# A two-layer transformer kernel: value products of the last heads by token tile, two heads normalised on VectorE, transfers of the first attention in another order

### Which function is being tuned?

```python
# attention 1 (NH=32, NKV=8, HD=16)        # attention 2 (H=32, KV=8, HD=128) has in addition
q, k, v = x @ wq, x @ wk, x @ wv           # q = q * cos + _rotate_half(q) * sin, and k likewise
scores = jnp.where(causal, q @ k.T * SCALE, min)
attn = jax.nn.softmax(scores, axis=-1)
out = (attn @ v).reshape(b, s, NH * HD) @ wo
...
x = x + _L0_attn_ref(_layernorm(x, axis=-1), L0_attn_wq, L0_attn_wk, L0_attn_wv, L0_attn_wo)
x = x + 0.5 * _L0_ffn_ref(...)
x = x + 0.5 * _L1_ffn_ref(...)
x = x + _L1_attn_ref(_layernorm(x, axis=-1), L1_attn_wq, L1_attn_wk, L1_attn_wv, L1_attn_wo)
x = x + 0.5 * _L1_ffn_ref(...)
```

### Which lines change?

In the first attention ScalarE fetches a projection of queries ahead of the exponentials of the same step, and SyncE issues at every fourth step: the high part of the maxima, the outputs of a group (`send_out`), the low part of the maxima, the spread inverses; before, it was both parts of the maxima, the inverses, the outputs. In the second attention the value products of the last pair of heads are made tile by tile, each tile in a bank of its own (banks 4 and 5), with 18 matmuls in place of 12 over the same 3 x 1280 columns; ScalarE and VectorE split each tile's output as it ends. The probabilities of heads 30 and 31 are normalised by VectorE and not by ScalarE.

```diff
--- before.py
+++ after.py
@@ -1442,10 +1442,10 @@
                 self.maxima_hi(act, n // self.GROUP - 1)
             if m % self.GROUP == 2 and m > self.GROUP:
                 self.copy_out(act, m // self.GROUP - 1)
+            if n in self.TAKE_STEPS:
+                self.fetch(act, self.TAKE_STEPS[n])
             if m >= 0:
                 self.exponentials(act, m)
-            if n in self.TAKE_STEPS:
-                self.fetch(act, self.TAKE_STEPS[n])
             if n in self.SPLIT_STEPS:
                 self.split_hi(act, self.SPLIT_STEPS[n])
             if n == self.NEXT_WEIGHTS:
@@ -1568,12 +1568,12 @@
             sp.dma_start(pr.a_k2[rows, half, UKV * u:UKV * u + UKV, :].bitcast(F32),
                          part[32 * u:32 * u + 32, :].bitcast(F32)).then_inc(done, 16)
 
-    def spread_maxima(self, sp, g):
+    def spread_maxima(self, sp, g, parts=range(2)):
 
         pr, u, at = self.pr, g // 2, 2 * (g % 2)
         after(sp, self.m_in, 32 * g)
-        for part, turned in ((0, self.m_hi), (1, self.m_lo)):
-            sp.wait_ge(turned, g + 1)
+        for part in parts:
+            sp.wait_ge((self.m_hi, self.m_lo)[part], g + 1)
             row = 3 * HD0 + part
             sp.dma_start(pr.a_q2[u][row::P // 2, at:at + 2, :].bitcast(F32),
                          pr.a_mm[self.turned_rows(g), part, :].bitcast(F32)).then_inc(self.m_in, 16)
@@ -1631,12 +1631,15 @@
             self.load(sp, n)
         for n in range(self.GROUP, H0 + self.GROUP):
             if n % self.GROUP == 0:
-                if self.GROUP < n <= H0:
-                    self.spread_maxima(sp, n // self.GROUP - 1)
+                turned = self.GROUP < n <= H0
+                if turned:
+                    self.spread_maxima(sp, n // self.GROUP - 1, (0,))
+                if n >= 3 * self.GROUP:
+                    self.send_out(sp, n // self.GROUP - 3)
+                if turned:
+                    self.spread_maxima(sp, n // self.GROUP - 1, (1,))
                 if 3 * self.GROUP < n <= H0:
                     self.spread_inverses(sp, n // self.GROUP - 4)
-                if n >= 3 * self.GROUP:
-                    self.send_out(sp, n // self.GROUP - 3)
             if n % self.GROUP == 2 and n > 3 * self.GROUP:
                 self.send_inverses(sp, n // self.GROUP - 3)
                 if n > H0:
@@ -1679,6 +1682,7 @@
     NORM_BANK = 0
     SPACED, APART = False, True
     S1, S0, TA, TC, O, W, Y = 0, 1, 2, 3, 4, 5, 6
+    LAST_O = O, W
 
     AHEAD_BANKS = (O, W, Y, Y + 1, W, O)
     tiles, tiles_out = NT, QT
@@ -1870,6 +1874,9 @@
         after(pe, self.o_lo, q)
         if q == 0:
             pe.wait_ge(self.taken, self.ahead)
+        if q == H1 // 2 - 1:
+            self.last_values(pe, q)
+            return
         both = pr.ps[:, self.O, :].rearrange("p (h n) -> p h n", h=2)
         for k in range(TB):
             d = slice(HD1 * (g % 2), HD1 * (g % 2) + HD1)
@@ -1881,6 +1888,23 @@
                                         stop=(k == TB - 1 and a == 2))
         last.then_inc(self.out, 1)
 
+    def last_values(self, pe, q):
+
+        pr, g = self.pr, q // 2
+        pe.wait_ge(self.taken, len(self.fills))
+        d = slice(HD1 * (g % 2), HD1 * (g % 2) + HD1)
+        for t in range(QT):
+            both = pr.ps[:, self.LAST_O[t], :].rearrange("p (h n) -> p h n", h=2)
+            for k in range(2 * t + 2):
+                ph, pl = (pr.r_pah, pr.r_pal) if k < 2 else (pr.r_pbh, pr.r_pbl)
+                at = max(OWN * k, P * t)
+                reached = slice(at, P * t + P) if k < 2 else slice(at - P, P)
+                ph, pl, out = ph[:, k % 2, :, reached], pl[:, k % 2, :, reached], both[:, :, at:P * t + P]
+                for a, v, p in ((0, pr.r_vh, ph), (1, pr.r_vl, ph), (2, pr.r_vh, pl)):
+                    last = self.nc.tensor.matmul(out, v[:, g // 2 % 2, k, d], p, start=(k == 0 and a == 0),
+                                                 stop=(k == 2 * t + 1 and a == 2))
+            last.then_inc(self.out, 1)
+
     def out_parts(self, q):
 
 
@@ -1888,7 +1912,8 @@
         views = (pr.ps[:, self.O, :], pr.r_oth[:, q % 2, :], pr.r_otl[:, q % 2, :])
         if q < H1 // 2 - 1:
             return [views]
-        return [[v.rearrange("p (h t n) -> p h t n", h=2, n=P)[:, :, t, :] for v in views] for t in range(QT)]
+        return [[v.rearrange("p (h t n) -> p h t n", h=2, n=P)[:, :, t, :]
+                 for v in (pr.ps[:, self.LAST_O[t], :], *views[1:])] for t in range(QT)]
 
     def results(self, pe, q, tiles):
 
@@ -1987,8 +2012,8 @@
 
     def out_lo(self, dve, q):
         pr = self.pr
-        dve.wait_ge(self.o_hi, q + 1)
-        for src, hi, lo in self.out_parts(q):
+        for n, (src, hi, lo) in enumerate(self.out_parts(q)):
+            dve.wait_ge(self.o_hi, q + n + 1)
             self.nc.vector.tensor_tensor(lo, src, hi.bitcast(F32), ALU.subtract).then_inc(self.o_lo, 1)
 
     def vector(self, dve):
@@ -2018,6 +2043,8 @@
             self.probs_lo(dve, h)
             if h + 1 < H1:
                 self.invert(dve, h + 1)
+            if self.NORMED_BY_DVE <= h + 1 < H1:
+                self.normalise_late(dve, h + 1)
             if h == 0:
 
                 self.take(dve, ("k", 1))
@@ -2054,6 +2081,16 @@
         for t, at, wide in ((1, 2 * P, SEQ), (0, 0, 2 * P)):
             p = pr.r_p[:, par, at:at + wide]
             self.nc.scalar.activation(p, p, ACT.Copy, scale=pr.r_inv[:, par, t:t + 1]).then_inc(self.prob, 1)
+
+    NORMED_BY_DVE = H1 - 2
+
+    def normalise_late(self, dve, h):
+
+        pr, par = self.pr, h % 2
+        dve.wait_ge(self.inv, h + 1)
+        for t, at, wide in ((1, 2 * P, SEQ), (0, 0, 2 * P)):
+            p = pr.r_p[:, par, at:at + wide]
+            self.nc.vector.tensor_scalar(p, p, pr.r_inv[:, par, t:t + 1], None, ALU.mult).then_inc(self.prob, 1)
 
     def probs_hi(self, act, h):
         for n, (src, hi, _) in enumerate(self.turned_views(h)):
@@ -2087,8 +2124,9 @@
         self.nc.scalar.copy(self.rotated_parts(fill)[0], self.pr.r_t[:, r % 2, :]).then_inc(self.t_hi, 1)
 
     def out_hi(self, act, q):
-        act.wait_ge(self.out, q + 1)
-        self.nc.scalar.copy(self.pr.r_oth[:, q % 2, :], self.pr.ps[:, self.O, :]).then_inc(self.o_hi, 1)
+        for n, (src, hi, _) in enumerate(self.out_parts(q)):
+            act.wait_ge(self.out, q + n + 1)
+            self.nc.scalar.copy(hi, src).then_inc(self.o_hi, 1)
 
     def ahead_scalar(self, act):
         first = self.pr.halves(NT)[0]
@@ -2132,7 +2170,7 @@
                 self.fetch(act, ("k", 1))
             if h - 1 in self.fill_of_step:
                 self.rotated_hi(act, self.fill_of_step[h - 1])
-            if h + 1 < H1:
+            if h + 1 < self.NORMED_BY_DVE:
                 self.normalise(act, h + 1)
             if h in self.fill_of_step:
                 self.fetch(act, self.fill_of_step[h])
```

### Where does the old version spend its time?

The page is one execution under the profiler, slowest core; times in us unless marked ns, Lnnn a source line. Parts: engine busy times, 40 slices in busy tenths (PEclk is TensorE's granted clock), DMA queues, the critical chain, the costliest instruction groups (busy, mean ns, idle before and its releaser), DMA issues.

```text
span 613.7 us, 9613 instructions; the slowest of 8 cores (605.4 to 613.7 us)
## 1 busy us (share of the span) xinstructions
PE 575.9 (94%) x3493; PEld 479.7 (78%) x3493; DVE 337.4 (55%) x849; ACT 315.2 (51%) x668; POOL 328.0 (53%) x254
## 2 busy tenths in 40 slices
PE   6999999898998998899999899899999999999976
PEld 6888887776766665788888679789998999989665
DVE  6155102657667823442223675677776777676644
ACT  3543333223565672543333455776676677756750
POOL 3688764300114261397664291786696768656411
PEclk9899999999898999999999998999999999999999
DMA  8632300083434321732210451242333234221000
GB/s 237 208 115 89 88 16 2 5 150 97 84 85 83 69 34 52 241 104 103 65 39 1 144 177 58 69 138 70 87 105 106 83 104 121 83 91 51 2 2 34
DMA packets 29183, 53.54 MB, mean 87 GB/s; under 512 B 9040, under 2 KB 9936, under 8 KB 29008
## 3 DMA queue, kind: packets, MB, share of 16 engines
q1 hardware_dynamic: 28896, 52.53, 30.5%
q10 hardware_dynamic: 240, 0.39, 0.4%
HBM read 44.65 MB, written 0.52 MB: 74 GB/s over the span
## 4 chain that ended last, share of the span: by engine, by line
PE 78%; DVE 11%; ACT 4%; DMA 3%; SPq 1%; issue 1%; ACTq 0%; DVEq 0%
PE ps L637 19%; PE ps L652 10%; PE ps L1812 6%; PE ps L1905 6%; PE ps L1880 5%; PE ps L1843 5%; PE ps L1826 4%; DVE ps L1291 3%; PE ps L1799 3%; PE ps L937 3%; PE ps L1157 2%; PE ps L1855 2%; PE ps L1188 2%; PE ps L1131 2%; PE ps L1066 2%; PE ps L1098 2%
## 5 line engine op out<-in xcount | busy, mean ns | idle before, releaser
L761 DVE SCALAR_TENSOR_TENSOR f_h<-ps,f_bias,f_silu 128x512 f32<-128x512 f32 (+1 forms) x24 | 16.8, 706 | 118.8 <-ACT f_silu L734 118.8
L788 POOL TENSOR_TENSOR f_lo<-f_raw,f_hi 128x1024 fp32r<-128x1024 f32 (+1 forms) x23 | 54.1, 2353 | 34.5 <-ACT f_hi L699 26.0
L637 PE MATMUL ps<-xh,f_hi 128*128 128x512 f32 (+1 forms) x176 | 67.8, 385 | 0.7 <-DVE xl L427 0.7
L637 PE MATMUL ps<-xl,f_hi 128*128 128x512 f32 (+1 forms) x176 | 67.7, 385 | 0.0
L637 PE MATMUL ps<-xh,f_lo 128*128 128x512 f32 (+1 forms) x176 | 67.7, 384 | 0.0
L1291 DVE CUSTOM_DVE_ANT_0 ps<-ps,a_causal 128x512 f32<-128x512 f32 (+3 forms) x128 | 58.8, 522 | 14.8 <-PE ps L1131 14.7
L1778 POOL TENSOR_TENSOR r_al<-r_raw,r_ah 128x512 fp32r<-128x512 f32 x40 | 51.0, 1293 | 14.3 <-DVE r_ql L2155 13.5
L1391 ACT ACTIVATE a_p<-ps 128x512 f32<-128x512 f32 (+1 forms) x96 | 43.6, 528 | 26.8 <-PE ps L1165 26.8
L815 POOL TENSOR_TENSOR f_hl<-f_h,f_hh 128x512 fp32r<-128x512 f32 (+1 forms) x24 | 30.1, 1259 | 50.7 <-ACT f_hh L739 50.7
L734 ACT ACTIVATE f_silu<-ps,f_bias 128x512 f32<-128x512 f32 (+1 forms) x24 | 15.5, 652 | 77.7 <-PE ps L637 74.8
L2148 POOL TENSOR_TENSOR r_t<-r_t,r_sw 128x512 f32<-128x512 f32 x22 | 28.3, 1284 | 48.7 <-DVE r_sw L1986 48.7
(11 more groups left out here) (202 smaller groups left out, 1735.5 us busy)
## 6 DMA issues: line engine op xcount, KB each, us to landing
r_raw<-in_at_w SPq DMA_DIRECT2D x80, 256.0 KB, 2.8
f_raw<-in_ffn_w SPq DMA_DIRECT2D x18, 769.0 KB, 4.5
a_raw<-in_at_w SPq DMA_DIRECT2D x10, 256.0 KB, 6.3
a_q<-a_qh SPq DMA_DIRECT2D x14, 128.0 KB, 4.4
x<-in_x SPq DMA_DIRECT2D x4, 256.0 KB, 5.1
a_k<-a_kh SPq DMA_DIRECT2D x16, 64.0 KB, 2.4
r_rope<-in_rope SPq DMA_DIRECT2D x1, 1024.0 KB, 7.4
a_q<-a_ql SPq DMA_DIRECT2D x7, 128.0 KB, 4.7
```

Source lines behind the costliest of these rows:

```text
L637: last = self.nc.tensor.matmul(pr.ps[:, bank, tok], w[buf][:, cols], x[:, c, tok], start=(c == 0 and a == 0), stop=(c == C - 1 and a == 2))
L788: self.nc.gpsimd.tensor_tensor(lo[:, part], raw[:, part], hi[:, part].bitcast(F32), ALU.subtract).then_inc(self.gu_lo, 1)
```

### How long did it take before?

| | |
|---|---|
| measured times | 614.57, 626.34, 627.0 us (median 626.34) |
| the profiled execution | 615.48 us, its span on the slowest core (core 2) 613.7 us |
| spans of the eight cores | 605.4 to 613.7 us; the granted clock 1.000 on cores 3 and 7, 0.983 on core 2 |
| busy share of the span | PE 94%, VectorE 55%, ScalarE 51%, GpSimd 53% |
| the chain that ended last | PE 78%, VectorE 11%, ScalarE 4%, DMA 3% |
| first attention, heads | about 130 to 235 us; PE busy 106.59 of 116 us from 130 to 246 us |
| granted clock in it, core 2 | 0.79 from 146 to 162 us, 0.89 from 178 to 194 us, 1.00 in the other stretches |
| second attention, last values | at 592.51 us |

### Faster or slower?

Change in run time: -1.1%.

The changed kernel takes 0.9887 of the time before, with a 95% interval of 0.9851 to 0.9923: 1.1% less, about 6.9 us of 614. Its six runs lie at 606.62 to 622.23 us with a median of 621.7 (before in the same comparison: 612.88 to 627.0, median 620.46); both medians hold runs in which cores of one die had a lower granted clock, and the ratio leaves those out. The forecast was 610.7 us from 615.5, a ratio of 0.992.

The account below looks back on a forecast made before the run. TensorE, 94% busy, was taken to bound both attentions. 2.8 us from the first attention, 0.6 from normalisation and 0.6 from the split make 4.0; with 0.8 for the clock, 615.5 us becomes 610.7, range 605.5 to 616.5.

Parts of the forecast that it names:

- That the kernel gets faster, by less than 2%: Whole kernel: 610.7 us from the profiled 615.5 us; within 2% has 0.91, faster by over 2% 0.07.
- The outputs land 1.4 us earlier, and one wait of TensorE goes: First attention, near 184.29 us: the new order takes issues of 0.54 and 0.61 us and a 0.3 us wait from in front.
- The fetch takes 1.4 us off TensorE: First attention: fetching ahead of the exponentials brings the queries' low part sooner; TensorE's 1.4 us of waits for it go.
- The clock gives back 0.8 us: First attention: shorter gaps keep the granted clock up on the slowest core; 1 to 3 us possible, 0.8 us counted.
- The second place named in the forecast: First attention: the second of two waits around which the granted clock was 0.79 and 0.89.
- The normalisation of heads 30 and 31 lies on the chain, 0.3 us each: Second attention, last two heads: 1.13 us each on the chain; VectorE saves 0.3 us a head, 0.6 us in all.
- The split of the outputs by tile saves 0.6 us: End of second attention: tile 0's split runs under tile 1's products; six more matmuls cost about 0.3 us; 0.6 us saved.
- The strongest way to the other side: First attention: shifted scores wait about 1 us in several groups, the clock falls again, 618 us; no chance of its own.

### Why was the prediction right, and which of its sizes were off?

The main cause of the measured 1.1% is two waits of TensorE in the first attention, and each was taken away by its own edit: the new order of SyncE's transfers alone gave 0.9952 of the time (0.9934 to 0.997), the fetch ahead of the exponentials alone 0.9957 (0.9936 to 0.9979). The end of the second attention adds 1.6 us, seen on every core whose clock stayed up in it. The three together give 0.9909 x (1 - 1.6/614) = 0.988, and 0.9887 was measured.

- **That the kernel gets faster, by less than 2%.** It was forecast at 610.7 us from 615.5 (0.992), and 0.9887 was measured, inside the range: 4.8 us were forecast and 6.9 came. The waits were found in the right places. Two of the terms were clearly too small, one a little too large and the clock's probably too small, so the sum came out 2.1 us short.
- **The outputs land 1.4 us earlier, and one wait of TensorE goes.** Mis-sized. The sum had 0.54 + 0.61 us of issues and 0.3 us of waiting for the low part of the maxima, for which no row was shown. SyncE stood about 1.7 us at that wait, for VectorE makes the low part only behind the maxima of the next head. The timeline of core 2 before:

```profile
174.43 0.27 ACT L1399 ACTIVATE a_mm<-ps 16x128 fp32r<-16x128 f32 x1 [1.21 <-PE ps L1141]
174.77 2.85 SPq L1578 DMA_DIRECT2D a_q<-a_mm  x2
...
176.77 0.28 DVE L1301 SCALAR_TENSOR_TENSOR a_mm<-ps,a_mm 16x128 fp32r<-16x128 f32 x1
...
178.32 0.59 SPq L1585 DMA_DIRECT2D a_rs<-a_o  x1
...
178.95 0.70 SPq L1587 DMA_DIRECT2D a_oc<-a_o  x1
```

  The high part (L1399) was ready at 174.70 us, the low part (L1301) at 177.05. With the low part behind the outputs (the changed kernel) the first of the outputs' two transfers is issued 0.6 us after that of the high part; before it was 3.55 us (178.32 - 174.77). The second of them also took 2.7 us to land and not 5.3. Counted from the issue of the high part the outputs landed after about 9.5 us before (178.95 + 5.3 - 174.77) and after 3.9 us with the change (171.09 + 2.7 - 169.84): over 5 us earlier, not 1.4. TensorE could gain no more than it had waited, so the landing is not the gain. A wait for the low part of 1.5 us stood in the next group too. With the order alone, the two intervals from the fourth to the sixth of the eight transposes of maxima took 20.37 us and not 22.47 on the mean of the cores: 2.1 us, not 1.4.
- **The fetch takes 1.4 us off TensorE.** Right. With the fetch alone the intervals from the first to the second transpose and from the third to the fourth were 1.05 and 0.3 us shorter.
- **The clock gives back 0.8 us.** Right in kind, its size on the slowest core not measured. Behind the first of these waits the granted clock fell to 0.50 on four of eight cores; on three of them the stretch from the second to the third transpose then took 11.5 us and not 9.4, 2.1 us more, on the fourth 10.35 us. The time is that of the slowest core, so more than the mean over the cores (0.8 us for this stretch) can count. What the waits themselves gave, 2.1 + 1.4 + 1.6 = 5.1 us, leaves 1.8 of the 6.9 us; that is an estimate for the clock, and no sharper than the interval of the ratio (2.2 us to either side). With only the order of SyncE changed it fell on seven of eight cores, with the fetch moved on none. That the idle time is the cause was shown apart: with the wait left and filled with idle products, the further fall was gone on eight of eight cores, all at a granted clock of 0.81 (10.05 us for the stretch; three of four cores at the same level took 12.13 without the filling, the fourth 11.00). The second place named in the forecast, 0.89 from 178 to 194 us, is also free of it in the changed kernel.
- **The normalisation of heads 30 and 31 lies on the chain, 0.3 us each.** Wrong for head 30. The 1.13 us in front of the values of a pair are those of its second head (29, then 31); the probabilities of head 30 are ready while TensorE still makes the values of heads 28 and 29. Only head 31 counts: 1.13 us on ScalarE became 0.76 on VectorE, and alone it gave 0.4 us, not 0.6.
- **The split of the outputs by tile saves 0.6 us.** Half of it. Alone it gave 1.2 us. The forecast's own terms, 0.59 + 0.43 us of splitting less 0.3 us for six more products, already come to 0.7 us, and to 0.9 with the hops. From the first value product to the first result product it was 3.36 us, and 2.32 us after, so 1.04 us: the whole of 0.59 and 0.43 us of splitting with its hops (1.2 us) goes, and six more products cost 0.17 us (2.32 against 2.15), not 0.3. The other 0.18 us is in the results themselves: six products take 1.47 us when they follow without a pause, and 1.65 us behind one.
- **The strongest way to the other side**, the shifted scores waiting for the low part, did not come in the changed kernel, but it is real: with the low part behind the outputs and the inverses left in front of both, the shifted scores waited 2.65 us, and one interval rose from 10.65 us to 13.8 and more, a fall of the clock included. What keeps the changed kernel clear of it is that the inverses go last.

Not settled is what the clock was worth in us on the slowest core as a time: the run with the filled wait was on a chip whose clock was low for other reasons, and only its windows and intervals can be compared.

### What carries over to other kernels?

A queue that issues in program order passes each wait on to all that stands behind it. So a transfer's delay is read from the start of the issue before it, waits included, not from the lengths of the issues; here a merged row of "2.85 us, x2", whose real issues were 0.55 us each, held 1.7 us of waiting. When such an order is changed, ask of each entry what it waits for, and put the entry with the latest wait last. And a short idle time of TensorE can cost more than itself: here a wait of 1.2 us was followed, on three of eight cores, by a stretch 2.1 us longer, and the time is set by the slowest core.

### What did the hardware show that was not expected?

- The granted clock fell behind a wait of 1.2 us on some cores and not on others with the same program and the same wait: four of eight before, seven of eight with only SyncE's order changed. On core 2 it was 0.50 from about 150.4 to 157 us; on core 1 it was back at 1.00 by 152 us. TensorE was busy for 0.43 of 1.50 us shortly before the fall on core 2.
- VectorE's multiplication by a scalar per partition, float32 from SBUF to SBUF, took 490 ns for 512 columns and 348 ns for 256, so 142 ns for 256 columns more; a subtraction of two tensors, one of them in PSUM, took 689 and 412 ns, 277 ns for the same. The rows of core 7 after the change, groups by line and form, 574 to 583 us:

```profile
L2093 DVE TENSOR_SCALAR r_p<-r_p,r_inv 128x512 f32<-128x512 f32 x2 | 1.0, 490 | 0.1
...
L2093 DVE TENSOR_SCALAR r_p<-r_p,r_inv 128x256 f32<-128x256 f32 x2 | 0.7, 348 | 0.0
```

  The Trainium skill, "VectorE: DVE Perf Modes", section "Mode 2×_2P — use both read ports for one tensor", says that an operation with a single tensor source in SBUF delivers two elements a cycle in float32 as well, and one with two tensors cannot. The slopes agree: 142 against 277 ns, though no run here has the subtraction with both tensors in SBUF.
- The 128 KB transfer of a group's outputs took 5.3 us from issue to landing before on core 2, and 3.2 us on core 3, with those of the queries issued right behind it; issued 2.9 us earlier relative to the maxima it took 2.7 us, and had landed before the first of the queries' transfers was issued.
